# Dense attention of a four-layer network: scores made once and kept in SBUF, with a running maximum per 512 queries

### Which function is being tuned?

```python
def _L3_ffn_ref(x, Wq, Wkv, Ws, Wo, bo):
    s = jax.nn.sigmoid(x @ Ws)
    vals, idx = jax.lax.top_k(s, TOPK)
    scores = jnp.zeros_like(s).at[bi, ti, idx].set(vals)
    q = (x @ Wq).reshape(b, t, H, DH).transpose(0, 2, 1, 3)
    kv = (x @ Wkv).reshape(b, t, 2, H, DH).transpose(2, 0, 3, 1, 4)
    k, v = (kv[0], kv[1])
    scale = DH ** (-0.5)
    attn = jax.nn.softmax(jnp.einsum('bhid,bhjd->bhij', q * scale, k), axis=-1)
    out = jnp.einsum('bhij,bhjd->bhid', attn, v)
    proj = jnp.einsum('bhtd,hde->bhte', out, Wo) + bo[None, :, None, :]
    return jnp.einsum('bhte,bth->bte', proj, scores)
```

### Which lines change?

The scores are made once, with the keys on the partitions. VectorE keeps two running elementwise maxima over the eight units of a group (from the third unit on), and ScalarE copies each unit's scores from PSUM to SBUF. At the end of a group VectorE joins the two maxima to 128 x 512, TensorE turns them by four transposes, VectorE reduces the turned tiles along the columns to the negated maximum of each query, and TensorE spreads that to `lift`, which is now in PSUM. VectorE then adds `lift` to the kept scores in SBUF, and the exponential follows as before. There are two PSUM slots for scores instead of three, and sixteen units of `P` in SBUF instead of eight. On VectorE maxima and shifts alternate, on ScalarE copies and exponentials, on TensorE scores and weighings.

```diff
-    QUADS, UNITS, AHEAD, NEXT, RING, SLOTS = 2 * CPB, 8, 12, 2, 8, 3
-    N = QUADS * UNITS
+    QUADS, UNITS, AHEAD, NEXT, RING, SLOTS = 2 * CPB, 8, 12, 2, 16, 2
+    N, PER_MAX = QUADS * UNITS, UNITS - 2
...
+        run, top = sc.sb("run", [128, 2, 2, CH]), sc.sb("top", [128, 2, CH])
...
+        s_ps, lift = sc.ps("s_ps", [128, SLOTS, 2, CH]), sc.ps("lift", [128, 2, CH])
...
+        def scored_in(g, limit):
+            return [x for x in (g + AHEAD, g + AHEAD + 1) if x < limit]
+        def exped_in(g, limit):
+            return [x for x in (g + NEXT, g + NEXT + 1) if 0 <= x < limit]
...
+                def score(it, g):
+                    p, quad, u = place(g)
+                    if g % (N // 2) == 0:
+                        pe.wait_ge(loaded[p], (it + g // N + 1) * (16 * N_DMA))
+                    reach(pe, copied, unit(it, g - SLOTS + 1))
                     for c in range(2):
+                        kt = 2 * u + c
+                        mm = pe.matmul(s_ps[:, g % SLOTS, c, :], k[half(c), p, kt * 128:(kt + 1) * 128],
+                                       q[half(c), p, (quad % CPB) * CH:(quad % CPB + 1) * CH], start=True, stop=True)
                     mm.then_inc(scored, 1)
...
+                def turn(it, g):
+                    n = quad_of(it, g)
+                    pe.wait_ge(joined, n + 1)
+                    reach(pe, shifted, (n - 1) * UNITS)
                     for t in range(4):
+                        at = slice(t * 128, (t + 1) * 128)
+                        mm = pe.transpose(lift[:, g // UNITS % 2, at], top[:, g // UNITS % 2, at], ident)
+                    mm.then_inc(turned, 1)
...
+                def emit(it, steps, limit):
+                    for g in steps:
+                        u = g % UNITS
+                        first = isinstance(it, int) and it == 0
+                        if u == 4 and g >= -4 and g - 2 + AHEAD < limit:
+                            turn(it, g - 4 + UNITS)
+                        for n, x in enumerate(scored_in(g, limit)):
+                            score(it, x)
+                            if g >= 0:
+                                weigh(it, g + n)
...
+                        if u == 0 and (g > 0 or not first and g == 0):
+                            z_sums(it, g - UNITS)
+                        if u == 2 and (g > 2 or not first and g == 2):
+                            project(it, g - 2 - UNITS)
+                        if u == 4 and g >= -4 and g - 2 + AHEAD < limit:
+                            spread_maxima(it, g - 4 + UNITS)
...
+                def keep(it, g):
+                    if g % UNITS < 2:
+                        act.wait_ge(scored, unit(it, g + 1))
+                    else:
+                        act.wait_ge(maxed, maxima_through(it, g))
+                    reach(act, weighed, unit(it, g - RING + 1))
+                    reach(act, pooled, unit(it, g - RING + 1))
+                    act.activation(P[:, g % RING, :, :], s_ps[:, g % SLOTS, :, :], ACT.Copy).then_inc(copied, 1)
...
+                        for n in range(2):
+                            if n < len(copies):
+                                keep(it, copies[n])
+                            if n == 0 and g % UNITS == 0 and (g > 0 or not first and g == 0):
+                                copy_o(it, g - UNITS)
+                            if n < len(exps):
+                                exp(it, exps[n])
...
+                def maxima(it, g):
+                    u = g % UNITS
+                    if u < 2:
+                        return
+                    dve.wait_ge(scored, unit(it, g + 1))
+                    if u < 4:
+                        wait(dve, copied, unit(it, g - 1))
+                        other = P[:, (g - 2) % RING, :, :]
+                    else:
+                        wait(dve, maxed, quad_of(it, g) * PER_MAX + (u - 3))
+                        other = run[:, u % 2, :, :]
+                    dve.tensor_tensor(run[:, u % 2, :, :], s_ps[:, g % SLOTS, :, :], other, ALU.max).then_inc(maxed, 1)
+
+                def join(it, g):
+                    n = quad_of(it, g)
+                    wait(dve, maxed, n * PER_MAX + PER_MAX)
+                    steps_done(dve.tensor_tensor(run[:, 0, :, :], run[:, 0, :, :], run[:, 1, :, :], ALU.max))
+                    reach(dve, turned, n - 1)
+                    dve.tensor_tensor(top[:, g // UNITS % 2, :], run[:, 0, 0, :], run[:, 0, 1, :], ALU.max).then_inc(joined, 1)
+
+                def negate(it, g):
+                    n = quad_of(it, g)
+                    dve.wait_ge(turned, n + 1)
+                    reach(dve, spread, n - 1)
+                    dve.tensor_reduce(neg[:, g // UNITS % 2, :], lift[:, g // UNITS % 2, :].rearrange("p (t k) -> p t k", t=4),
+                                      AX.X, ALU.max, negate=True).then_inc(neg_ready, 1)
+
+                def shift(it, g):
                     if g % UNITS == 0:
+                        dve.wait_ge(spread, quad_of(it, g) + 1)
+                    at = P[:, g % RING, :, :]
+                    dve.wait_ge(copied, unit(it, g + 1))
+                    dve.tensor_tensor(at, at, lift[:, g // UNITS % 2, :].unsqueeze(1).to_broadcast([128, 2, CH]), ALU.add).then_inc(shifted, 1)
...
+                        for n in range(2):
+                            if n < len(tops):
+                                maxima(it, tops[n])
+                            if n == 0 and u == 2 and g > 0 and lag:
+                                weights(it, g - 2 - UNITS)
+                            if n == 0 and u == 4 and g >= -4 and g - 2 + AHEAD < limit:
+                                negate(it, g - 4 + UNITS)
+                            if n == 1 and u == 2 and g + AHEAD < limit:
+                                join(it, g + AHEAD - 6)
+                            if n == 1 and u == 4 and g > 0 and lag:
+                                add(it, g - 4 - UNITS)
+                            if n < len(shifts):
+                                shift(it, shifts[n])
```

More of the change, by code:

```diff
@@ L2306, in dense_attention @@
         P = sc.sb("P", [128, RING, 2, CH])
-        mx, neg = sc.sb("mx", [128, 2, 4, 2]), sc.sb("neg", [128, 2, 4])
-        lift = sc.sb("lift", [128, 2, CH])
+        run, top = sc.sb("run", [128, 2, 2, CH]), sc.sb("top", [128, 2, CH])
+        neg = sc.sb("neg", [128, 2, 4])
         ones_f = sc.sb("ones_f", [128, 2])
@@ L2312, in dense_attention @@
         o_sb = sc.sb("o_sb", [128, 2, CH])
-        s_ps = sc.ps("s_ps", [128, SLOTS, 2, CH])
+        s_ps, lift = sc.ps("s_ps", [128, SLOTS, 2, CH]), sc.ps("lift", [128, 2, CH])
         o_ps, x_ps = sc.ps("o_ps", [128, CH]), sc.ps("x_ps", [128, CH])
         loaded, cleared = [sc.sem("loaded0"), sc.sem("loaded1")], sc.sem("cleared")
-        neg_ready, spread, lifted = sc.sem("neg_ready"), sc.sem("spread"), sc.sem("lifted")
-        scored, taken, exped, weighed, pooled = sc.sem("scored"), sc.sem("taken"), sc.sem("exped"), sc.sem("weighed"), sc.sem("pooled")
+        scored, copied, maxed, joined = sc.sem("scored"), sc.sem("copied"), sc.sem("maxed"), sc.sem("joined")
+        turned, neg_ready, spread, shifted = sc.sem("turned"), sc.sem("neg_ready"), sc.sem("spread"), sc.sem("shifted")
+        exped, weighed, pooled = sc.sem("exped"), sc.sem("weighed"), sc.sem("pooled")
         zs_ready, z_ready, z_read = sc.sem("zs_ready"), sc.sem("z_ready"), sc.sem("z_read")
@@ L2320, in dense_attention @@
         own, alone, sp_waits, pool_waits = sc.sem("dve_step"), sc.sem("dve_waits"), sc.sem("sp_waits"), sc.sem("pool_waits")
+        act_waits, pe_waits = sc.sem("act_waits"), sc.sem("pe_waits")
         N_DMA = 5
@@ L2324, in half, with reach, unit, place @@
             return slice(64 * c, 64 * c + 64)
[L2326 to L2339, removed]
+        def reach(eng, sem, value, alone=None):
+            if not isinstance(value, int) or value > 0:
+                wait(eng, sem, value, alone)
+        def unit(it, g):
+            return it * N + g
+        def place(g):
+            return g % N // (N // 2), g % N // UNITS, g % UNITS
+        def quad_of(it, g):
+            return it * QUADS + g // UNITS
+        def maxima_through(it, g):
+            return quad_of(it, g) * PER_MAX + max(g % UNITS - 1, 0)
         def heads(eng, emit):
-            emit(0, True, False)
+            emit(0, range(-AHEAD, N, 2), N * NH3)
             with eng.Fori(1, NH3 - 1) as it:
[L2344 to L2348, removed]
+                emit(it, range(0, N, 2), N * NH3)
+            emit(NH3 - 1, range(0, N, 2), N)
+        def scored_in(g, limit):
+            return [x for x in (g + AHEAD, g + AHEAD + 1) if x < limit]
+        def exped_in(g, limit):
+            return [x for x in (g + NEXT, g + NEXT + 1) if 0 <= x < limit]
         with nc.Block() as block:
@@ L2369, in _ @@
             def _(pe):
[L2370 to L2376, removed]
-                    for c in range(2):
[L2378 to L2385, removed]
```

(176 more changed lines are left out.)

5 lines of the change are left out of this document (removed).

### Where does the old version spend its time?

One profiled execution on the slowest core, in us unless ns is written; L12 is line 12 of the kernel. 1 busy time (PEld: TensorE's weight loads), 2 busy tenths in 40 slices (PEclk: granted clock), 3 DMA queues, 4 the chain that ended last, 5 costly groups with the idle time before them and its releaser, 6 DMA issues. The chain is left out here.

```text
span 6843.4 us, 83076 instructions
## 1 busy us (share of the span) xinstructions
PE 5162.8 (75%) x23563; PEld 1824.3 (27%) x23563; DVE 5173.7 (76%) x6576; ACT 4130.7 (60%) x5995; POOL 1828.8 (27%) x1241
## 2 busy tenths in 40 slices
PE   4799987698468687333334687878758999999999
PEld 2233333233122122000001122222214444444443
DVE  5799994444756563898995799999964888888887
ACT  3566663434534356898995799999961333333333
POOL 0277761000200000000000000000002777777776
PEclk7899999799678899555556899999987999999999
DMA  0000000000131211000001332332221101110110
GB/s 19 27 1 0 0 0 18 16 0 0 61 74 39 44 40 22 12 0 4 0 0 64 44 43 38 42 44 38 39 40 31 31 16 32 32 32 16 32 32 13
DMA packets 205439, 177.21 MB, mean 26 GB/s; under 512 B 145522, under 2 KB 186750, under 8 KB 196830
## 3 DMA queue, kind: packets, MB, share of 16 engines
q1 hardware_dynamic: 205038, 172.33, 12.9%
HBM read 121.05 MB, written 51.23 MB: 25 GB/s over the span
## 5 line engine op out<-in xcount | busy, mean ns | idle before, releaser
L2183 DVE TENSOR_REDUCE cs_neg<-cs_s_ps 128x1 f32<-128x1024 f32 x1024 | 1185.3, 1215 | 79.1 <-PE cs_s_ps L2047 60.1
L2101 ACT ACTIVATE cs_E<-cs_s_ps,cs_neg 128x1024 f32<-128x1024 f32 x1024 | 1137.3, 1116 | 82.0 <-DVE cs_neg L2183 66.2
L2456 ACT ACTIVATE da_P<-da_P 128x1024 f32<-128x1024 f32 x512 | 541.3, 1057 | 930.9 <-DVE da_P L2531 912.0
L2497 POOL TENSOR_TENSOR da_psum<-da_psum,da_P 128x1024 f32<-128x1024 f32 x384 | 905.6, 2358 | 366.8 <-ACT da_P L2456 333.4
L2514 DVE TENSOR_REDUCE da_mx<-da_s_ps 128x1 f32<-128x1024 f32 x512 | 623.9, 1220 | 198.7 <-PE da_s_ps L2380 198.6
L1474 PE MATMUL hypb_o_ps<-hypb_P,hypb_vq 128*32 128x512 f32 (+3 forms) x640 | 194.5, 932 | 607.2 <-DVEq L1865 403.3
L2047 PE MATMUL cs_s_ps<-cs_q,cs_k 64*128 64x512 bf16 x2048 | 401.3, 396 | 274.7 <-ACT cs_E L2101 233.4
L2531 DVE TENSOR_TENSOR da_P<-da_s_ps,da_lift 128x1024 f32<-128x1024 f32 x512 | 600.6, 1215 | 3.5 <-PE da_s_ps L2384 3.4
L2380 PE MATMUL da_s_ps<-da_k,da_q 64*128 64x512 f32 x2048 | 553.1, 618 | 21.3 <-DMA da_v<-vf 15.7
L2058 PE MATMUL cs_r_ps<-cs_E,cs_w 128*32 128x512 f32 x4096 | 550.7, 612 | 2.4 <-POOL cs_w L2143 0.9
L673 POOL TENSOR_TENSOR scan_hC<-scan_h,scan_c_sb 128x512 f32<-128x512 f32 x256 | 401.2, 1587 | 496.7 <-DVE scan_h L710 496.7
(11 more groups left out here) (444 smaller groups left out, 9296.6 us busy)
## 6 DMA issues: line engine op xcount, KB each, us to landing
da_q<-qf SPq DMA_DIRECT2D x32, 512.0 KB, 9.3
da_k<-kf SPq DMA_DIRECT2D x32, 512.0 KB, 10.4
cs_q<-q_parts SPq DMA_DIRECT2D x384, 32.0 KB
cs_k<-k_parts SPq DMA_DIRECT2D x384, 32.0 KB
qf<-cs_side_sb SPq DMA_DIRECT2D x32, 256.0 KB, 3.4
kf<-cs_side_sb SPq DMA_DIRECT2D x32, 256.0 KB, 4.5
vf<-cs_side_sb SPq DMA_DIRECT2D x32, 256.0 KB, 5.3
da_v<-vf SPq DMA_DIRECT2D x16, 512.0 KB, 11.3
```

The source lines that it names most:

```text
L2101: act.activation(E[:, seg.slot(t, E_RING), h, :], s_ps[:, seg.slot(u, RING, 2), :], ACT.Exp, bias=neg[:, g, j, h:h + 1], accum_out=z[:, g, ...
L2183: dve.tensor_reduce(neg[:, g, j, h:h + 1], s_ps[:, seg.slot(u, RING, 2), :], AX.X, ALU.max, negate=True).then_inc(maxed, 1)
L2456: act.activation(P[:, g % RING, :, :], P[:, g % RING, :, :], ACT.Exp).then_inc(exped, 1)
L2497: pool.tensor_tensor(psum[:, :, :], psum[:, :, :], P[:, g % RING, :, :], ALU.add).then_inc(pooled, 1)
```

### How fast was the old version?

| What | Value |
|---|---|
| Time, median of 3 runs | 6832.75 us |
| The profiled execution's own time beside its span | not given / 6843.4 us |
| TensorE busy in the whole span | 5162.8 us (75%) |
| VectorE busy | 5173.7 us (76%) |
| ScalarE busy | 4130.7 us (60%) |
| GpSimd busy | 1828.8 us (27%) |
| Where the dense attention lies in the span | the last quarter, from about 5,260 us |

### Faster or slower?

Slower: a run takes 7.0% more time than it did.

The changed kernel takes 7316.5 us (median of 4 runs, 7306.43 to 7325.7). Against the kernel before, 6829.8 us in the same comparison, it is slower by 7%: ratio 1.0703, 95% interval 1.0685 to 1.0721. The loss of 487 us lies wholly in the dense attention: the first 5,240 us of both spans hold the same work (TensorE busy 3581.71 and 3579.53 us, VectorE 3887.44 and 3889.24 us).

What follows compares the result with a forecast made beforehand. VectorE was to bound the dense attention: 20 us a group of 512 queries plus about 2 us for order and late scores. At 22 us, 2.6 us less, 64 groups give 166 us: 6,670 us, range 6,580 to 6,800.

Steps and rivals of the forecast that it cites:

- About 2 us a group for dependent steps and late scores: Dense attention: about 2 us added to VectorE's 20 us for its short dependent steps and scores late around the transposes.
- VectorE's 20 us a group: Dense attention: fourteen passes 16.7 us, joining 1.8, negated reduction 0.6, small operations 0.9; VectorE becomes the limit.
- the join, put at 1.8 us: VectorE in the dense attention: joining the maxima adds one and a half passes, 1.8 us a group.
- TensorE falls from 24.6 to about 16.6 us a group and no longer bounds the stage: Dense attention: dropping the second making of scores saves 8.6 us a group; four transposes add about 0.7.
- The clock should hold at 1.00: TensorE in the dense attention: near 75% busy, it keeps the full clock, as the stage before did at 82%.
- The way to the other side: Dense attention: two score buffers chain score, maximum and copy; about 27 us a group, kernel about 6,980 us; slower 0.12.
- the 22 us of the prediction: Dense attention: forecast time of a group, VectorE's 20 us plus about 2 us, 2.6 us less than before.

### Why was the prediction wrong?

The prediction was 6,670 us; the change made 7316.5, where the kernel before took 6829.8. The main cause is the order of the work on TensorE and ScalarE. Twice in each group of 512 queries TensorE stands with an instruction at the head of its queue that waits for a late result (four transposes for VectorE's join, 4.5 us; the first weighing for ScalarE's copy of the output sums, 3.4 us), with scores behind it that could have been made. With the transposes moved behind two units of scores, the copy moved forward in ScalarE's order, and nothing else changed, the kernel took 6832.73 us, the time of the kernel before: 484 us came back, in effect the whole loss. The gain that was forecast on top of that was missing for a second cause, GpSimd's sums, which hold up two of VectorE's instructions: with six of the seven sums of a group cut to 32 of 512 columns as well, the kernel took 6652.02 us, 181 us less again.

- **About 2 us a group for dependent steps and late scores.** This is the step that failed. VectorE was idle 10.0 us a group, 9.3 of them before its maxima, nearly all for scores. The prediction had taken the engines' loads and left a lump for their order; it had not followed what stands at the head of each queue when a group ends. Moving the copy of the output sums alone gave 317 us, moving the transposes alone 95, both 484: while one stop remains, TensorE comes late from it.
- **VectorE's 20 us a group.** It was busy 22.7. The fourteen passes kept their price (1.21 and 1.22 us for 1.22 before). Two terms were mis-sized: the join, put at 1.8 us, has a pass of 128 x 512 that took 2.7 us instead of 0.6, and a product of 128 x 4, one of the small operations, took 0.78 us where it took 0.23 before. Both have two inputs in SBUF and wait for GpSimd's sum of the moment: with GpSimd's sums cut short they took 0.69 and 0.17 us. Together they cost 2.6 us a group too much, 166 us in all.
- **TensorE falls from 24.6 to about 16.6 us a group and no longer bounds the stage.** It no longer bounds the stage, but the 16.6 us did not come: it was busy 23.8 us a group, in part at the lower clock, and still 20.2 us with the two instructions moved and GpSimd's sums cut short, at a granted clock of 0.97. Why it stays above 16.6 even there was not tested; four score matmuls by themselves take 1.13 us in these traces, where the kernel before ran eight in a row in 1.88 us.
- **The clock should hold at 1.00, as an earlier stage with TensorE busy 82% held it and this one would be near 75%.** Wrong: TensorE was busy 73% (654.65 of 900 us), near the forecast, and was granted 0.85. (In the earlier stage ScalarE, 167.22 of 170 us, was as full as VectorE, 166.11, which the prediction called the limit.) It was not the smaller load alone: with the two instructions moved, TensorE had the same matmuls to run and was granted 0.92, and 0.97 with GpSimd's sums cut short as well. The slow matmuls in the trace follow each stop (2.08 us for a unit's scores after 4.5 us of standing, 1.13 us later).
- **The way to the other side: two score buffers that force score, maximum and copy into one chain, 27 us a group.** The slowness was there, 32.7 us, but not by this mechanism: with the two slots unchanged and the two instructions moved a group took 24.9 us, and with GpSimd's sums cut short as well 22.1 us, the kernel then 2.8% less than before. That is the 22 us of the prediction, and VectorE's share of it, 19.9 us, is the 20 us of its sum: what it left out was the order and GpSimd. In part the agreement is luck, for TensorE, at 20.2 us, only just fits into the 22 us, and this kernel leaves out most of the denominators' sums.

### What carries over to other kernels?

When a change takes the load off the engine that bounds a stage, its queue can decide next, as here: go through each engine's order once per period and ask of every instruction that waits for another engine what stands behind it and could run. Where an instruction that waits for the end of a long chain (a join, a copy) stood ahead of independent work, moving it behind that work, or its producer forward, gave back 484 us here; the producer's own queue counts as part of the wait. A VectorE pass with both inputs in SBUF beside a busy GpSimd is priced with the rest of GpSimd's instruction, not by its size alone (here 2.7 us for 0.69).

### What did the runs show of the hardware?

A VectorE `tensor_tensor` with both inputs in SBUF and a GpSimd `tensor_tensor` hold each other up. In the timeline of one group the join of 1024 starts at 6106.54 and GpSimd's sum at 6106.67; that sum takes 3.30 us where 2.36 is usual. The next pass of 512 then starts at 6107.80 and ends at 6110.51, 0.54 us after the sum's end at 6109.97; undisturbed it takes 0.69 us. VectorE's passes with one input in PSUM, beside the same sums, keep 1.21 and 1.22 us. With six of GpSimd's seven sums of a group cut to 32 of 512 columns, the pass of 512 took 0.69 us in the mean instead of 2.68. The Trainium skill's page "SBUF — State Buffer", section "SBUF: two separate sides", says that a VectorE instruction with two SBUF inputs and a GpSimd instruction that reads SBUF share a pair of ports under an exclusive lock, and that the later of the two blocks until the first has finished; the trace agrees in both orders, with 2.71 for 0.69 us on one side and 3.30 for 2.36 us on the other.

The clock of TensorE fell although no transfer held it up: stops of 4.5 and 3.4 us for VectorE and ScalarE, two in each 32.7 us, were followed by stretches of 6.7 and 3.5 us with 0.52 and 0.57 of the full clock, in which a unit's scores took 1.5 to 1.8 times as long; in the mean 0.85 was granted. The Trainium skill's page "TensorE: Matmul & The Clock Gate", section "HAM oscillation — how this bites in real kernels", tells of a kernel whose waits for transfers set the clock back at each tile; this trace agrees, with waits of another kind. How much of the 484 us is the slower clock and how much the standing itself was not separated. As an estimate, scores and weighings kept TensorE busy 1,334.9 us in the changed kernel (687.4 and 647.5) and 1,207.8 us with the two instructions moved (607.8 and 600.0), so the longer matmuls make about 130 us of it at most.
